# Sparse graph attention: gathers that wait for ring room are issued behind the next step's power operation

## The edit

`ring_after[n]` is the tile that must be summed before the gathers of tile n may write the ring; `free`, one more than that tile, is the step in which VectorE sums it. Where `free` is even and at least 4, the gathers now stand one step later, in an odd step, and so behind that step's power operation and scatters. The bound n-2 and the other bounds stay. By this formula the gathers of tiles 7 and 8 move from step 4 to 5, of tile 16 from 12 to 13, of tile 18 from 14 to 15, of tile 19 from 16 to 17, and of tiles 29 and 30 from 26 to 27; the other 25 stay where they were, and so does the order of the gathers among themselves.

```diff
-        step = max(n - 4, min(n - 2, ring_after[n] + 1), 0 if n < TG else (T - TG - 4) // 2 + 4)
+
+        free = ring_after[n] + 1
+        step = max(n - 4, min(n - 2, free + (free >= 4 and free % 2 == 0)), 0 if n < TG else (T - TG - 4) // 2 + 4)
         gather_step.append(max(step, gather_step[-1]) if n else 0)
```

## What the kernel has to compute

```python
mask = adj.astype(jnp.float32) + jnp.eye(n, dtype=jnp.float32)
q, k, v = ((h @ W.T + b).reshape(n, N_HEADS, D_K) for W, b in ((Wq, bq), (Wk, bk), (Wv, bv)))
scores = jnp.einsum('nhd,mhd->hnm', q, k) / jnp.sqrt(jnp.float32(D_K))
scores = jnp.where(mask[None, :, :] == 0, jnp.float32(-1000000000.0), scores)
ctx = jnp.einsum('hnm,mhd->nhd', jax.nn.softmax(scores, axis=-1), v).reshape(n, D_MODEL)
h1 = _layer_norm(h + ctx @ Wo.T + bo, ln1_g, ln1_b)
ff = jax.nn.relu(h1 @ W1.T + b1) @ W2.T + b2
return _layer_norm(h1 + ff, ln2_g, ln2_b)
```

## Baseline

| | before |
|---|---|
| time, median of 3 runs (lowest to highest) | 713.56 us (713.16 to 714.68) |
| the profiled execution | 712.54 us, span 710.7 us |
| TensorE busy (matmul) | 479.7 us, 67% |
| VectorE busy | 449.2 us, 63% |
| GpSimd busy | 368.7 us, 52% |
| ScalarE busy | 321.6 us, 45% |

### One profiled run, no edit

The page is one execution under the profiler, slowest core; times in us unless marked ns, Lnnn a source line. Parts: engine busy times, 40 slices in busy tenths (PEclk is TensorE's granted clock), DMA queues, the critical chain, the costliest instruction groups (busy, mean ns, idle before and its releaser), DMA issues. The chain is left out here.

```text
span 710.7 us, 8067 instructions
## 1 busy us (share of the span) xinstructions
PE 479.7 (67%) x2222; PEld 370.5 (52%) x2222; DVE 449.2 (63%) x1117; ACT 321.6 (45%) x673; POOL 368.7 (52%) x390
## 2 busy tenths in 40 slices
PE   3899869833324533157999608579689897799991
PEld 1565445522213322035788507557577785678881
DVE  7355555573327898987779307899687984971112
ACT  1543344342245653372455306445355563566552
POOL 6311111127577444282787677488788788412213
PEclk9999999976655876668899958879999998999996
DMA  7999999999999989862520536145645346000001
GB/s 252 368 393 393 361 399 385 405 363 386 318 352 411 398 333 345 317 229 68 168 59 7 172 98 188 45 126 170 197 135 152 119 141 193 24 15 16 24 15 47
DMA packets 56431, 152.53 MB, mean 215 GB/s; under 512 B 14479, under 2 KB 30351, under 8 KB 48192
## 3 DMA queue, kind: packets, MB, share of 16 engines
q1 hardware_dynamic: 36656, 96.54, 36.1%
q0 software_dynamic: 19728, 55.44, 24.7%
HBM read 137.68 MB, written 21.27 MB: 224 GB/s over the span
## 5 line engine op out<-in xcount | busy, mean ns | idle before, releaser
L514 POOL DMA_INDIRECT ring<-rec_scratch,rec x157 | 182.7, 1164 | 47.9 <-issue 47.3
L572 ACT ACTIVATE adj_b_sb<-adj_i_sb 128x2048 bf16<-128x2048 int32 x64 | 122.1, 1908 | 149.9 <-DMA adj_i_sb<-in_adj 140.3
L1159 PE MATMUL bank<-w_sb,uT 128*128 128x256 f32 x512 | 127.4, 406 | 4.2 <-ACT uT L646 4.1
L1146 PE MATMUL bank<-h1T,w_sb 128*128 128x256 f32 x512 | 123.9, 394 | 8.0 <-ACT uT L646 8.0
L1077 PE MATMUL bank<-adj_b_sb,bit_diag 128*128 128x256 bf16 x512 | 82.4, 331 | 55.7 <-DVE adj_b_sb L755 39.5
L1159 PEld LDWEIGHTS bank<-w_sb,uT 128*128 128x128 f32 x512 | 102.4, 205 | 22.0 <-ACT uT L646 7.3
L1146 PEld LDWEIGHTS bank<-h1T,w_sb 128*128 128x128 f32 x512 | 99.3, 198 | 25.8 <-issue 12.1
L1077 PEld LDWEIGHTS bank<-adj_b_sb,bit_diag 128*128 128x128 bf16 x512 | 59.0, 118 | 77.7 <-issue 34.8
L510 POOL DMA_INDIRECT ring<-rec_scratch,rec x32 | 50.4, 1575 | 79.4 <-issue 68.3
L646 ACT ACTIVATE uT<-bank,b_sb 128x256 f32<-128x256 f32 x128 | 58.2, 475 | 59.5 <-PE bank L1146 59.4
L1120 PE MATMUL bank<-ident,ctx 128*128 128x128 f32 x64 | 15.3, 327 | 94.4 <-DVE ctx L920 94.4
(11 more groups left out here) (121 smaller groups left out, 670.9 us busy)
## 6 DMA issues: line engine op xcount, KB each, us to landing
adj_i_sb<-in_adj SPq DMA_DIRECT2D x64, 1024.0 KB, 9.1
rec_scratch<-y_sb SPq DMA_DIRECT2D x12, 512.0 KB, 8.4
rec_scratch<-uT SPq DMA_DIRECT2D x10, 512.0 KB, 8.0
rec_scratch<-ring SPq DMA_DIRECT2D x10, 512.0 KB, 7.1
ring<-in_xT SPq DMA_DIRECT2D x32, 128.0 KB, 7.8
ring<-rec_scratch,rec POOLq DMA_INDIRECT x189, 4.4
y_sb<-in_x SPq DMA_DIRECT2D x12, 128.0 KB, 6.8
uT<-in_x SPq DMA_DIRECT2D x10, 128.0 KB, 7.5
```

Source lines behind the costliest of these rows:

```text
L514: pool.indirect_dma_start(ring[:, u + 2 + i, :], None, kv_rows, bass.IndirectOffsetOnAxis(rec[:, s, i:i + 1], 0), bounds_check=2 * N - 1, ...
L572: nc.scalar.activation(adj_b_sb[:, t % 2, half * HALF:(half + 1) * HALF], adj_i_sb[:, i % AB, :], ACT.Square, accum_out=row_sum[:, t, half ...
L1146: ins = nc.tensor.matmul(ff1_ps_at(u, f), w1_sb[:, k, f * P:(f + 1) * P], h1T[:, k, :], start=k == 0, stop=k == KD - 1)
L1159: nc.tensor.matmul(ff2_bank(u, i)[:, 0:D], uT[:, f, i * P:(i + 1) * P], w2_sb[:, f, :], start=f == 0, stop=False)
```

## Measured

Change in run time: -3.0%.

The changed kernel took 690.71 us (median of four runs, 687.55 to 694.49) against 713.36 us before (708.26 to 714.68): ratio 0.9698, 95% interval 0.9629 to 0.9766, which is 16.7 to 26.5 us less. Repeated later on one chip with more runs of the kernel before, it took 692.7 us against 710.62 us: ratio 0.9758, interval 0.9706 to 0.981, or 17.2 us less by the ratio.

A forecast was written before the change was run, and what follows sets the result against it. The prediction took GpSimd's instruction stream to bound the kernel from 394 to about 604 us, with TensorE the limit after step 26's gain. Sum: 713.6 - 9.5 - 6.5 = 697.6 us, rounded 697.5 us, range 692 to 706 us.

The forecast's parts named there:

- The longest wait: VectorE's 26.43 us wait, tile 16's gathers overtaken: VectorE resumes about 22 us earlier, but gives most of this back.
- The first part: GpSimd's stream from its 9.08 us wait before 462.01 us until step 26: about 9.5 us earlier.
- The tail: From step 26, where TensorE becomes the bound: at most 7.4 us of idle time to gain, 6.5 us counted.
- The base: Time of the kernel before, from which the gains were subtracted: 713.6 us.
- The first moves: Moves at step 4: no gain, since other things bind the stretch before 394 us.
- The way to end slower: Overtaken gathers land later, VectorE waits for rows at five steps: about 716 us; chance of slower 0.04.

## Afterwards

### Why the prediction was right in its mechanism and too cautious in its time

**The main cause.** The kernel became faster, 17.2 us by the ratio of the measurement with more runs (692.7 against 710.62 us, ratio 0.9758), mainly because two power operations no longer stand behind gathers in GpSimd's in-order program: the eight gathers of tile 18 (step 14 to 15) and the seven of tiles 29 and 30 (step 26 to 27). With tile 18 moved alone the kernel took 703.64 against 710.62 us; with tiles 29 and 30 moved alone, 700.31 against 710.62 us. With all moved but tile 18, it kept 9.1 of about 17 us. In the traces, from the first gather of the second group of tiles (tile 14) to the last power operation, the whole change is worth 17.7 us and those two parts alone 6.7 and 8.9 us, together 15.6 us. With all moved but tile 16 it is 16.4 us, so 1.3 us need the move of tile 16 as well; the other 0.8 us were not traced to a move. Tile 19 was never moved alone, and tiles 29 and 30 were never put back alone.

**The longest wait was not the prize, as predicted.** VectorE waited 26.43 us for the power operation behind the 17 gathers of tile 16. The prediction said that VectorE would resume about 22 us earlier and give most of this back two steps later, where it would be about 10 us ahead. Counted from the first gather of tile 14, it was 22.3 us ahead at the first of the two and 10.5 us at the second. With tile 16 moved alone the waits went from 26.43 and 7.18 us to 4.15 and 29.37 us, and the time stayed (ratio 1.0007, 0.998 to 1.0034). The next power operation stands behind the same gathers, and GpSimd had been issuing without a gap.

**The first part, right in kind and near in size.** For the stretch up to step 22 the prediction took the smaller of 10 us (tile 18's gathers overtaken) and the 9.08 us that GpSimd idled for ring room ahead of tile 19, and yet counted 9.5 us, more than the smaller. With tile 18 moved alone that idle time fell to 0.86 us, but the kernel gained only 6.2 us (3.7 to 8.7), because VectorE's own two steps after its long wait, 14.13 us, then set the pace. In the changed kernel, where tile 16 has moved as well, `mean_shift` of step 22 began at 511.76 us, 124.57 us after the first gather of tile 14 at 387.19 us, against 133.48 us before (527.38 less 393.90): 8.9 us less.

**The tail, a term that was mis-sized.** This is the step that failed. For the end of the gathers, where TensorE becomes the limit, the prediction said that TensorE "can gain no more than its idle time there, 23.00 - 15.63 = 7.4 us", and counted 6.5 us. With tiles 29 and 30 moved alone the stretch to the last power operation became 8.9 us shorter; between the same two points of TensorE's program, steps 28 to 30, its idle time fell by 5.97 us and its busy time by 3.08 us. In the changed kernel these are 6.72 and 1.40 us, and 8.8 of the 17.7 us fall behind step 22. The idle time was sized well, but it was no upper bound, because TensorE's matmuls were also slower after the wait. The timeline of TensorE of the kernel before, its wait and the 16 matmuls behind it, and the window of these matmuls (start and end, length, busy time of TensorE, its weight loads, VectorE, ScalarE and GpSimd, granted clock as a share of 2.4 GHz, DMA share, GB/s):

```profile
597.44 1.11 PE L1138 MATMUL bank<-ident,early 128*128 128x128 f32 x4 [4.45 <-ACT early L625]
598.35 6.07 PE L1159 MATMUL bank<-w_sb,uT 128*128 128x256 f32 x16
```

```profile
597.40:604.30 6.90, 6.86 (x21) 5.75 (x22) 6.62 (x11) 2.94 (x8) 5.68 (x5) 0.57 0.48 152
```

and the same in the kernel after, where nothing was waited for:

```profile
576.25 0.60 PE L1140 MATMUL bank<-ident,early 128*128 128x128 f32 x4
576.69 3.62 PE L1161 MATMUL bank<-w_sb,uT 128*128 128x256 f32 x16
```

```profile
576.20:580.20 4.00, 4.00 (x23) 3.53 (x21) 3.79 (x9) 2.50 (x6) 3.39 (x3) 1.00 0.71 212
```

The 16 matmuls took 6.07 us after 4.45 us of idling and 3.62 us without it, 2.45 us less. The granted clock was 0.57 in the window of the kernel before, near the lower level of 1.2 GHz, and 1.00, the full 2.4 GHz, in that of the kernel after. The Trainium skill says in "TensorE: Matmul & The Clock Gate", Part 1, that idling drops the clock from 2.4 to 1.2 GHz and that activity brings it back; the trace agrees by those two windows.

The length of a wait alone did not tell whether slower matmuls follow. The next wait of the kernel before was 2.60 us, with the clock at 1.00 behind it (607.46 to 611.20 us) and 16 matmuls in 3.62 us; the changed kernel waited only 1.96 us at the same place, and then the clock was 0.69 (583.11 to 588.20 us) and the same 16 took 5.18 us:

```profile
607.46 0.44 PE L1120 MATMUL bank<-ident,ctx 128*128 128x128 f32 x2 [2.60 <-DVE ctx L920]
607.74 3.62 PE L1146 MATMUL bank<-h1T,w_sb 128*128 128x256 f32 x16
```

```profile
582.72 0.60 PE L1122 MATMUL bank<-ident,ctx 128*128 128x128 f32 x2 [1.96 <-DVE ctx L922]
583.11 5.18 PE L1148 MATMUL bank<-h1T,w_sb 128*128 128x256 f32 x16
```

This is why the changed kernel won back less busy time than the one with tiles 29 and 30 moved alone. What decides it was not tested.

**The base, taken as fixed.** The sum began at 713.6 us, the median of three runs, and took it as given. It accounts for more of the distance than the gain does: of the 6.9 us between the sum of 697.6 us and the 690.71 us first measured, 3.0 us are the base (710.62 us in the repetition), 1.9 us the gain (17.9 us, 710.62 less 692.7, in place of 16.0 us), and 2.0 us lie between the two measurements of the changed kernel, 690.71 and 692.7 us. The kernel before took between 706.12 and 713.24 us in 15 runs on one chip, and the changed kernel's two profiles, at spans of 685.7 and 689.9 us, differ by 4.2 us in when the first gather of tile 14 was issued (387.19 and 391.41 us) and by 0.1 us from there to the last power operation. The early stage, where the DMA engines are busy for 96% of the time or more (from 20 to 272 us), varies by some microseconds from execution to execution: the first `variance` operation of VectorE, which stands ahead of every moved gather, began between 271.99 and 276.62 us in the four profiles with the gathers of tiles 7 and 8 moved and between 274.02 and 278.32 us in the four without. The first pair of profiles holds the two ends, 6.3 us apart in favour of the changed kernel, and this is luck as far as the ranges tell. What causes the variation was not tested.

**The first moves.** The prediction gave the moves of tiles 7 and 8 nothing. They were never run alone. From the `variance` of step 5 to the first gather of tile 14, the four profiles with them moved took 114.8 to 115.2 us and the four without 115.6 to 116.3 us, so about 0.9 us of the gain may be theirs.

**The way to end slower.** The prediction's strongest way to a slower kernel was that the overtaken gathers land later and VectorE waits for their rows. It did not: over the whole kernel VectorE waited 4.3 us for gathered rows before its first operation on a tile and 4.9 us after the change, while its waits for the power operation fell from 52.9 to 38.4 us.

### What to carry to other kernels

When an engine with an in-order program is saturated, the longest wait that it causes need not be what it costs: ask where the waiting engine stops next. Here a wait of 26 us was free and one of 7 us was dear, because the second one also kept back the ring room for which the saturated engine then stood idle for 9.08 us. A short operation that others wait for should stand ahead of long issues whose data are needed steps later; and where a wait idles TensorE, read the granted clock behind it: slower matmuls there add to the idle time, as the 2.45 us did here.

### What was not expected of the hardware

Moving single gathers changed which of them are slow to issue: most hold GpSimd for 1.00 us, with 0.30 us between two, but a few hold it 2 to 5.5 us, such as 4.62 us for the first gather of tile 18 in the changed kernel, which took 1.04 us before. With tile 18 moved alone it took 1.05 us, and the third gather of that tile 5.53 us:

```profile
438.76 5.53 POOL L516 DMA_INDIRECT ring<-rec_scratch,rec  x1 [0.30 <-issue]
```

In sum over the whole kernel GpSimd was busy 372.4 and 369.0 us in the two profiles of the changed kernel, against 368.7 us before, so nothing was saved there. What makes single gathers slow was not tested.
